# Channel mix's second product: three fp32r products with split operands in place of one native float32 product

## What was changed

In the passes, the second product of the channel mix becomes three fp32r products. The weights are split into `wfv_h` and `wfv_l` ahead of the passes; the squared hidden group is written twice by ScalarE (`hh` rounded, `hr` in float32) and VectorE subtracts the two into `hl`. The last sequence's channel mix keeps the native product: its weights are loaded again, unhalved, into the space of `xres` and `obuf`, and VectorE multiplies the result by 0.5. The sums of the counts 1 and 3 of a pass are formed one hidden group later (`TOTALS`).

```diff
-TOTALS = (1, 2, 4, 5)
+TOTALS = (1, 3, 4, 6)
...
-        hr = [sb(f"h{i}", [P, T]) for i in range(4)]
+        hr = [sb(f"h{i}", [P, T]) for i in range(2)]
...
-        wfv = round_take(HF * C).bitcast(F32).rearrange("p (f o) -> p f o", f=HF)
+        wfv_h, wfv_l = (round_take(HF * C).rearrange("p (f o) -> p f o", f=HF) for _ in range(2))
+        hh, hl = ([round_take(T) for _ in range(3)] for _ in range(2))
...
@@ sync @@
+            sp.wait_ge(out_ready, NSEQ - 1)
+            sp.dma_start(out_b[NSEQ - 2], obuf).then_inc(out_stored, 16)
+            sp.dma_start(wfv[:, 0:HF // 2, :], w_fv[:, 0:HF // 2, :]).then_inc(fv_again, 16)
+            sp.wait_ge(out_stored, 16 * (NSEQ - 1))
+            sp.dma_start(wfv[:, HF // 2:HF, :], w_fv[:, HF // 2:HF, :]).then_inc(fv_again2, 16)
+            sp.wait_ge(tok_psum, 1)
+            sp.dma_start(xboth.rearrange("p a (j c) -> p (a j) c", j=2), x_b[NSEQ - 1]).then_inc(xres_in, 16)
...
@@ scalar, ffn @@
+                    if f >= 2:
+                        after(act, hl_ready, b * HF + f - 1)
                     if f >= 3:
-                        after(act, h_used, b * HF + f - 3)
+                        after(act, h_used, b * HF + f - 2)
                     act.wait_ge(fk_done, b * HF + f + 1)
-                    A.activation(hr[f % 4][:, :], K_[:, f % 2, :], ACT.Relu).then_inc(relu_done, 1)
+                    A.activation(hr[f % 2][:, :], K_[:, f % 2, :], ACT.Relu).then_inc(relu_done, 1)
                     act.wait_ge(relu_done, b * HF + f + 1)
-                    A.activation(hr[f % 4][:, :], hr[f % 4][:, :], ACT.Square).then_inc(hh_ready, 1)
+                    A.activation(hh[f % 3], hr[f % 2][:, :], ACT.Square)
+                    A.activation(hr[f % 2][:, :], hr[f % 2][:, :], ACT.Square).then_inc(hh_ready, 1)
...
@@ tensor, hidden_out @@
                 for m in range(CC):
-                    last = M.matmul(O_[:, m, :], wfv[:, f, m * P:(m + 1) * P], hr[f % 4][:, :], start=(f == 0), stop=(f == HF - 1))
+                    o = slice(m * P, (m + 1) * P)
+                    M.matmul(O_[:, m, :], wfv_h[:, f, o], hh[f % 3], start=(f == 0), stop=False)
+                    M.matmul(O_[:, m, :], wfv_l[:, f, o], hh[f % 3], start=False, stop=False)
+                pe.wait_ge(hl_ready, b * HF + f + 1)
+                for m in range(CC):
+                    last = M.matmul(O_[:, m, :], wfv_h[:, f, m * P:(m + 1) * P], hl[f % 3], start=False, stop=(f == HF - 1))
...
@@ vector @@
+            def hidden_low(b, f):
+                dve.wait_ge(hh_ready, b * HF + f + 1)
+                if f >= 3:
+                    after(dve, h_used, b * HF + f - 2)
+                V.tensor_tensor(hl[f % 3], hr[f % 2][:, :], hh[f % 3].bitcast(F32), ALU.subtract).then_inc(hl_ready, 1)
...
@@ vector, wkv: in a pass that is not the last @@
                     scan(ap, c, kv)
+                    hidden_low(b - 1, 0)
...
                     decide(b, 0)
                         count()
+                        hidden_low(b - 1, 1)
...
                     ch.step(V.scalar_tensor_tensor(num[:, c, :], kv[:, c, :], first[:, c:c + 1], ap[:, c, 0:T], ALU.mult, ALU.add))
+                    hidden_low(b - 1, 2)
                     decide(b, 1)
                     count()
...
                 ch.step(V.scalar_tensor_tensor(num, th, 1.0, num, ALU.add, ALU.mult))
+                    hidden_low(b - 1, 3)
...
                     decide(b, 2)
                     count()
+                    hidden_low(b - 1, 4)
...
                 V.tensor_copy(y_h[:, :, :], kv).then_inc(y_ready, 1)
...
                     decide(b, 3)
+                    hidden_low(b - 1, 5)
...
@@ vector, a pass @@
                 wkv(b, True)
                 if more:
                     mix1(b + 1, 1 - k)
+                if more:
+                    hidden_low(b - 1, 6)
+                hidden_low(b - 1, 7)
                 norm2(b, True)
```

More of the change, by code:

```diff
@@ L84, in build @@
         st = gates[:, 0:6 * NT].rearrange("p (t s) -> p t s", s=6)
-        xsel = sb("xsel", [P, T])
-        xs = sb("xs", [P, T])
+        xboth = sb("xboth", [P, 2, T])
+        xsel, xs = xboth[:, 0, :], xboth[:, 1, :]
         sgn = sb("sgn", [P, 8])
@@ L107, in round_take @@
             return rounded[:, taken[0] - n:taken[0]]
-        taken[0] = 5120
+        taken[0] = 0
         y_h, y_l, xm1_h, xm1_l = (round_take(CC * T).rearrange("p (c t) -> p c t", c=CC) for _ in range(4))
         wproj_h, wproj_l = (round_take(5 * CC * C).rearrange("p (w c o) -> p w c o", w=5, c=CC) for _ in range(2))
+        assert taken[0] == CC * F * 2 + FF * C * 2 + CC * CAP * 2
         xm2_h, xm2_l = (round_take(CC * T).rearrange("p (c t) -> p c t", c=CC) for _ in range(2))
         wfk_h, wfk_l = (round_take(CC * H).rearrange("p (c o) -> p c o", c=CC) for _ in range(2))
-        wfv = round_take(HF * C).bitcast(F32).rearrange("p (f o) -> p f o", f=HF)
+        wfv_h, wfv_l = (round_take(HF * C).rearrange("p (f o) -> p f o", f=HF) for _ in range(2))
+        hh, hl = ([round_take(T) for _ in range(3)] for _ in range(2))
         taken[0] = 0
@@ L146, in chunks @@
             return take(CC * T).rearrange("p (c t) -> p c t", c=CC)
+        wfv = arena[:, at[0] - 2 * TT * C:at[0]].rearrange("p (f o) -> p f o", f=HF)
         thf, x4T = chunks(), chunks()
+        hn = [hr[0][:, :], hr[1][:, :], x4T[:, 0, :], x4T[:, 1, :]]
         assert at[0] == FFN_END
@@ L222, in build @@
         params_in, bits_in, weights_mixed = sem("params_in"), sem("bits_in"), sem("weights_mixed")
-        fv_halved, fv_placed = sem("fv_halved"), sem("fv_placed")
+        fv_high, fv_low, hl_ready, fv_again = (sem(n) for n in ("fv_high", "fv_low", "hl_ready", "fv_again"))
+        fv_again2 = sem("fv_again2")
         x_in = [sem(f"x_in{g}") for g in range(4)]
@@ L390, in _ @@
                 sp.wait_ge(z_stored[k], 16 * NSEQ // 2)
-            sp.wait_ge(fv_placed, 16)
+            sp.wait_ge(fv_low, 2)
             sp.dma_start(xres, x_b[0]).then_inc(xres_in, 16)
-            with sp.Fori(0, NSEQ - 1) as b:
+            with sp.Fori(0, NSEQ - 2) as b:
                 sp.wait_ge(out_ready, b + 1)
@@ L627, in ffn @@
                 A.activation(thf, R_[:, :, :], ACT.Tanh, scale=0.5).then_inc(thf_ready, 1)
+                native = isinstance(b, int) and b == NSEQ - 1
                 for f in range(HF):
+                    if native:
+                        act.wait_ge(fk_done, b * HF + f + 1)
+                        act.wait_ge(h_used, b * HF + max(f - 3, 0))
+                        A.activation(hn[f % 4], K_[:, f % 2, :], ACT.Relu).then_inc(relu_done, 1)
+                        act.wait_ge(relu_done, b * HF + f + 1)
+                        A.activation(hn[f % 4], hn[f % 4], ACT.Square).then_inc(hh_ready, 1)
+                        between(f)
+                        continue
+                    if f >= 2:
+                        after(act, hl_ready, b * HF + f - 1)
                     if f >= 3:
-                        after(act, h_used, b * HF + f - 3)
+                        after(act, h_used, b * HF + f - 2)
                     act.wait_ge(fk_done, b * HF + f + 1)
-                    A.activation(hr[f % 4][:, :], K_[:, f % 2, :], ACT.Relu).then_inc(relu_done, 1)
+                    A.activation(hr[f % 2][:, :], K_[:, f % 2, :], ACT.Relu).then_inc(relu_done, 1)
                     act.wait_ge(relu_done, b * HF + f + 1)
-                    A.activation(hr[f % 4][:, :], hr[f % 4][:, :], ACT.Square).then_inc(hh_ready, 1)
+                    A.activation(hh[f % 3], hr[f % 2][:, :], ACT.Square)
+                    A.activation(hr[f % 2][:, :], hr[f % 2][:, :], ACT.Square).then_inc(hh_ready, 1)
                     between(f)
@@ L685, in _ @@
             xm1_high(1)
+            act.wait_ge(fv_in, 16)
+            for i in range(2):
+                f = slice(i * HF // 2, (i + 1) * HF // 2)
+                A.activation(wfv_h[:, f, :], raw_fv[:, f, :], ACT.Copy, scale=0.5).then_inc(fv_high, 1)
             act.wait_ge(z_ready, 7)
@@ L691, in _ @@
             logits(5)
-            act.wait_ge(fv_halved, 1)
-            A.dma_start(wfv, raw_fv).then_inc(fv_placed, 16)
             norm2(0, None)
@@ L855, in hidden_out @@
                 pe.wait_ge(hh_ready, b * HF + f + 1)
-                for m in range(CC):
-                    last = M.matmul(O_[:, m, :], wfv[:, f, m * P:(m + 1) * P], hr[f % 4][:, :], start=(f == 0), stop=(f == HF - 1))
+                if isinstance(b, int) and b == NSEQ - 1:
+                    pe.wait_ge(fv_again if f < HF // 2 else fv_again2, 16)
+                    for m in range(CC):
+                        last = M.matmul(O_[:, m, :], wfv[:, f, m * P:(m + 1) * P], hn[f % 4], start=(f == 0), stop=(f == HF - 1))
+                    last.then_inc(h_used, 1)
+                    return
+                for m in range(CC):
+                    o = slice(m * P, (m + 1) * P)
```

(26 more changed lines are left out.)

## What the kernel has to compute

```python
def _channel_mix_block(x, time_mix, combined_mix, Fk, Fv, Fr):
    xm = _mix(x, time_mix, combined_mix)
    k = jnp.square(jax.nn.relu(xm @ Fk.T))       # 256 -> 1024
    kv = k @ Fv.T                                # 1024 -> 256: the product that is changed
    return jax.nn.sigmoid(xm @ Fr.T) * kv

x = _ln(x, ln1_g, ln1_b)
x = x + _time_mix_block(x, ...)                  # projections, a scan, a division, Wo
x = _ln(x, ln2_g, ln2_b)
x = x + _channel_mix_block(x, ...)
```

## The kernel as it stood

| What | Value |
|---|---|
| Time, median of 3 runs | 652.68 us (652.41 to 653.43) |
| Profiled execution: its own time, its span | 652.37 us, 650.6 us |
| Busy share of the span: TensorE, VectorE, ScalarE, GpSimd | 90%, 76%, 59%, 33% |
| Busy in the 40 us from 220 to 260 us: TensorE, VectorE, ScalarE, GpSimd | 38.99, 32.17, 24.63, 8.35 us |
| One pass, start of `kv` to start of the next (230.41 to 275.27) | 44.86 us |
| Share of the chain that ended last: TensorE, VectorE, ScalarE | 67%, 14%, 7% |
| Native second product (L857), 256 records | 118.9 us busy |
| Square of a hidden group on ScalarE (L634), mean of 64 | 631 ns |

### One profiled run, no edit

One profiled execution on the slowest core, in us unless ns is written; L12 is line 12 of the kernel. 1 busy time (PEld: TensorE's weight loads), 2 busy tenths in 40 slices (PEclk: granted clock), 3 DMA queues, 4 the chain that ended last, 5 costly groups with the idle time before them and its releaser, 6 DMA issues.

```text
span 650.6 us, 10028 instructions
## 1 busy us (share of the span) xinstructions
PE 586.6 (90%) x3314; PEld 465.0 (71%) x3314; DVE 495.4 (76%) x856; ACT 386.0 (59%) x608; POOL 214.4 (33%) x159
## 2 busy tenths in 40 slices
PE   1647799999999999999999996899999999999991
PEld 0522565775766766766757764578999999999991
DVE  5788358498496795894984987976988888898860
ACT  3297637466566474484665643536677777776750
POOL 1435210321221213203212212032466656657543
PEclk9977899999999999999999998999999999999997
DMA  7552310010010100100200100428677878878712
GB/s 270 184 163 70 135 53 1 1 64 2 14 51 0 50 14 0 64 0 0 64 0 2 63 1 7 187 37 297 211 196 233 255 200 238 249 201 275 206 25 32
DMA packets 36133, 66.97 MB, mean 103 GB/s; under 512 B 7440, under 2 KB 30224, under 8 KB 31504
## 3 DMA queue, kind: packets, MB, share of 16 engines
q1 hardware_dynamic: 29568, 56.74, 25.4%
q0 software_dynamic: 6144, 8.65, 7.6%
q10 hardware_dynamic: 400, 1.31, 0.6%
HBM read 52.54 MB, written 13.11 MB: 101 GB/s over the span
## 4 chain that ended last, share of the span: by engine, by line
PE 67%; DVE 14%; ACT 7%; issue 6%; DMA 2%; POOL 2%; SPq 1%; ACTq 0%; DVEq 0%; POOLq 0%
PE pair L857 15%; PE pair L270 12%; PE pair L272 12%; PE pair L271 12%; DVE arena L1232 4%; PE pair L821 1%; DVE arena L1250 1%; DMA arena<-in_w_proj 1%; PE pair L935 1%; PE pair L929 1%; PE pair L839 1%; PE pair L930 1%; PE pair L951 1%; ACT arena L558 1%; PE pair L980 1%
## 5 line engine op out<-in xcount | busy, mean ns | idle before, releaser
L270 PE MATMUL pair<-rounded 128*128 128x256 f32 (+1 forms) x640 | 206.6, 323 | 0.2 <-DVE rounded L1463 0.2
L272 PE MATMUL pair<-rounded 128*128 128x256 f32 (+1 forms) x640 | 195.2, 305 | 0.0
L271 PE MATMUL pair<-rounded 128*128 128x256 f32 (+1 forms) x640 | 194.8, 304 | 0.0
L449 POOL TENSOR_TENSOR rounded<-arena,rounded 128x512 fp32r<-128x512 f32 (+1 forms) x44 | 72.6, 1666 | 267.4 <-DVE rounded L1282 142.9
L270 PEld LDWEIGHTS pair<-rounded 128*128 128x128 f32 x640 | 122.4, 191 | 8.5 <-issue 4.9
L271 PEld LDWEIGHTS pair<-rounded 128*128 128x128 f32 x640 | 122.4, 191 | 8.1 <-issue 4.5
L272 PEld LDWEIGHTS pair<-rounded 128*128 128x128 f32 x640 | 122.1, 191 | 5.6
L857 PE MATMUL pair<-h,rounded 128*128 128x512 f32 x256 | 118.9, 592 | 0.0
L751 ACT ACTIVATE arena<-pair,arena 128x256 f32<-128x256 f32 x128 | 53.8, 471 | 51.4 <-PE pair L272 51.3
L857 PEld LDWEIGHTS pair<-h,rounded 128*128 128x128 f32 x256 | 47.8, 189 | 38.4 <-issue 34.6
L632 ACT ACTIVATE h<-pair 128x512 f32<-128x512 f32 x64 | 38.0, 594 | 56.6 <-PE pair L272 55.6
(11 more groups left out here) (194 smaller groups left out, 992.0 us busy)
## 6 DMA issues: line engine op xcount, KB each, us to landing
zT<-in_fc SPq DMA_DIRECT2D x32, 1024.0 KB, 7.3
zT<-in_x SPq DMA_DIRECT2D x16, 256.0 KB, 4.4
token_rows<-arena SPq DMA_DIRECT2D x8, 512.0 KB, 3.0
arena<-in_x SPq DMA_DIRECT2D x8, 512.0 KB, 3.6
y<-arena SPq DMA_DIRECT2D x8, 512.0 KB, 2.9
arena<-in_fc_b SPq DMA_DIRECT2D x16, 128.0 KB, 4.2
arena<-in_w_proj SPq DMA_DIRECT2D x1, 1280.0 KB, 8.1
arena<-in_w_fk SPq DMA_DIRECT2D x1, 1024.0 KB, 6.4
```

The lines of the kernel that those rows point to most:

```text
L270: nc.tensor.matmul(o, wh, xh, start=start, stop=False)
L271: nc.tensor.matmul(o, wh, xl, start=False, stop=False)
L272: return nc.tensor.matmul(o, wl, xh, start=False, stop=stop)
L449: G.tensor_tensor(lo, v, hi.bitcast(F32), ALU.subtract).then_inc(done, 1)
```

## A guess before measuring

It took TensorE as nearly always busy, VectorE close behind with its slack used up by the subtractions. 652.7 us plus 2 for seven passes plus 1.5 for last pass and tail gave 656 us, 80% between 645 and 664.

## Measured

Run time went down by 0.72%.

The changed kernel takes 647.93 us (median of 4 runs, 647.63 to 649.26) against 652.54 us for the kernel before, run beside it: a ratio of 0.9928, 95% interval 0.9916 to 0.994. That is 4.6 us less. The time lies inside the predicted range of 645 to 664 us and on the other side of the kernel before than the forecast. The profiled execution took 647.76 us, with a span of 645.9 us.

A forecast was written before the change was run, and what follows sets the result against it.

The forecast's parts named there:

- the net sum for a pass: Steady passes: from 0.2 us shorter to 0.6 us longer, taken as plus 0.3 us a pass, 2 us in seven.
- The price of 0.5 to 1 us for the mixing's low part: Mixing's low part, formerly on GpSimd during VectorE's wait, now meets the norm's small operations: 0.5 to 1 us a pass.
- the 0.7 us that the last two groups were to keep: Last two hidden groups of a pass: only their 0.7 us of TensorE's saving is kept.
- the product's gain is spent on the subtractions: Hidden groups: 2.7 us a pass freed on TensorE, while eight subtractions add 5.5 us to VectorE, using up its 5.5 us wait.
- the sixth subtraction is caught behind GpSimd: Right behind y, during GpSimd's low part, where a 0.75 us operation took 2.21 us; TensorE cannot close its group without it.
- y comes about 3 us later: Five of the eight subtractions stand ahead of the rounded y on VectorE, which comes about 3 us later.
- the last pass and the tail lose 1 to 2 us: They have no count to hide behind and must reload 1 MB of weights before the last product: 1 to 2 us more.
- The path named for the other side: Waits for keys (1.5 us) and last group close as TensorE is ahead; a pass loses 1.5 us: 643 us; faster 0.30.

## Looking back

### Why the prediction was wrong

The change has two parts: the second product of the channel mix as three fp32r products instead of a native float32 one, with eight more subtractions on VectorE in each pass, and two of the search's counts summed by TensorE one hidden group later. The prediction, 656 us, priced the first part alone. Measured were 647.93 us against 652.54 us.

**The main cause of the measured outcome is the later summing of the counts.** With it alone, in the kernel before, the time is 646.92 us (ratio 0.992, 0.9898 to 0.9941), a pass 43.85 us instead of 44.87: all that the changed kernel gains, whose pass is 43.82 us. With it taken out of the changed kernel the time is 650.88 us. In the kernel before, TensorE, which holds 67% of the chain that ended last, reached the product that sums a count before VectorE had counted: the count's product started at 237.41 us, where nothing else would have held it beyond 236.59. One hidden group later the count is long there.

The two parts do not add up. Alone the later counts bring 5.9 us and the product with its subtractions 1.9 us; together they bring 4.6 to 4.8. Either part alone brings a pass to 43.8 or 43.9 us while the granted clock is 1.00. Beside the product the later counts act in another way: without them TensorE waits 1.58 us for a count, which an undisturbed pass does not feel (43.83 us), since the sixth subtraction closes the group in any case; but behind that wait the clock fell to its lower level, 1.2 GHz, in two of the six profiled passes, and these took 44.60 us. That the wait is what brought it down is likely and not shown.

**The failed step is the net sum for a pass,** "from 0.2 us shorter to 0.6 us longer". Measured is a pass 1.05 us shorter. Two terms of the sum failed. The price of 0.5 to 1 us for the mixing's low part, which now meets the norm's small operations, measured nothing; over seven passes that is 3.5 to 7 us, and the kernel with the product alone, with the counts where they were, is 5.1 us below the 656 us. And the sum has no term for the counts, though the diff changes `TOTALS`, and none of the rows it was made from is a wait of TensorE; beside the product the later counts measured 3.0 us (650.88 to 647.93). Of the 8.1 us between 656 and 647.93, then, 5.1 lie with the first part and 3.0 with the counts. The Trainium skill's page "Perfetto Trace Analysis", section "Optimization Strategy", says to take the gaps of the most-contended engine and to find for each what it waited for. Here that engine's largest such gap inside a pass, 2.6 us in four passes, is the one that the gain came from.

**That the low part meets the norm costs nothing.** One small operation took 0.53 us instead of 0.17, and VectorE still waits 1.36 us for the key projection behind it. The term took an overlap to be on the path without asking which wait ends last. Counted from the start of `kv`, VectorE's product of keys and values in each pass, the norm's statistics begin 0.32 us sooner than before, and the keys' operation 1.06 us sooner: the 0.7 us that the last two groups were to keep are kept whole.

**That the product's gain is spent on the subtractions: right beside the later counts, and only there.** It was reasoned that 2.7 us a pass are freed on TensorE and all lost again. With the later counts in place a pass takes 41.98 us with the subtractions cut to 8 columns, 43.82 us with them in full, and 43.92 us with the native product (last five passes of each): the product frees 1.94 us in effect, the subtractions take back 1.84. Without the later counts the product with its subtractions does shorten a pass, to 43.83 us where the clock stays at 1.00 and to 44.23 us on the mean of six.

**That the sixth subtraction is caught behind GpSimd: right in size.** A 0.75 us operation had taken 2.21 us there, and the subtraction takes 2.21 us. TensorE stands 1.62 us for it. But this was a symptom of a full VectorE: with that subtraction put ahead of y, a pass fell by only 0.36 us, and VectorE was left with no wait for TensorE at all. The Trainium skill's page "SBUF — State Buffer", section "SBUF: two separate sides", describes a port pair that GpSimd and a VectorE operation with two SBUF inputs share, where the one that starts first holds it as an exclusive lock for the whole instruction. The trace agrees: GpSimd's operation starts 0.71 us ahead of the subtraction with two inputs, which ends 0.55 us after it, while the 128x1 operation with 0.27 us and the norm's statistics from PSUM with 1.42 us run beside GpSimd at their usual length.

**That y comes about 3 us later: too much.** The cast of y starts 18.63 us behind `kv` instead of 16.58, so 2.05 us later. Five subtractions cost 0.60 us each from start to start, not 0.69, and fill waits of VectorE that had been there, among them 0.7 us for a total.

**That the last pass and the tail lose 1 to 2 us: right, at the lower end.** In one profiled execution they give back 2.1 us and in a second 0.9. Both have 0.35 to 0.4 us more up to the end of the last sequence's channel mix and 0.7 us for the multiplication by 0.5 that the reloaded, unhalved weights need (0.69 us, on the path). The first has in addition a slow transfer of the first expert's rows, 2.48 us instead of the 1.33 us of the second execution and of the kernel before, so that does not come with the change; what makes it slow is open. TensorE never waits for the reloaded weights.

**The path named for the other side** (a pass shorter by 1.5 us because TensorE's lead closes VectorE's waits) came about by half: VectorE's wait of 1.0 us for the last hidden group is gone, but the wait for the keys stayed at 1.36 us of 1.5.

### What to carry to other kernels

Read every hunk of a diff as a change of its own, the one-line ones first, and look up the busiest engine's own waits by what ended them: moving the counts, to which a wait of 0.7 us in each pass of a bound engine pointed, was worth 5.9 us here, and 2.7 us a pass of shorter products that another engine had to pay for were worth 1.9. Run each part of a change alone as well as both: two parts that shorten the same pass need not add. When a cheaper product moves work to a second engine, compare that engine's idle time in the pass with the added work before anything else: where they are close, the gain is spent, and clearing one visible stall lets the next one appear. A small product that waits for a side task belongs as far behind its operand as the reader of its result can bear.

### What the runs showed of the hardware

A native float32 product of 128x512 holds TensorE 0.86 us (two in 1.72 us) where an fp32r product takes 0.23, a factor of 3.7, at a granted clock of 1.00. The Trainium skill's page "FP8 and Floating Point Precision", section "TensorE Precision Notes", gives four passes for true FP32, which with 0.23 us each would be 0.92 us, called an estimate; the rows come out a little below.

A wait costs more than its row shows. For count 1 the row has 0.67 us, and by the start times the next hidden group came 0.93 us late. For count 3, with count 1 moved, no row has a wait, and the next group came 0.19 us late.

With the product changed and the counts left, the clock fell behind two of TensorE's waits of 1.6 us. Behind one of them the granted clock was 0.57 from 280 to 284 us, two products of 128x512 started 0.42 us apart instead of 0.23, and the pass took 44.60 us instead of 43.83. The same wait left the clock at 1.00 in other passes of that execution.
